# Six local attention layers: the engines' loop written out, with constants in place of registers

### What does this kernel compute?

```python
def attn_layer(x, Wqkv, qs, ksc, Wo):
    qkv = x @ Wqkv                       # 16 heads of 64
    q, k, v = jnp.split(qkv, 3, -1)
    ...
    q = l2norm(q) * qs
    k = l2norm(k) * ksc
    q = q * cos * scale + rotate_half(q) * sin * scale
    k = k * cos * inv + rotate_half(k) * sin * inv
    out = local_attention(q, k, v)       # windows of 32, each sees itself and the one before
    return out.transpose(0, 2, 1, 3).reshape(b, n, INNER) @ Wo

for i in range(DEPTH):                   # DEPTH = 6
    x = attn_layer(shift_tokens(x), Wqkv[i], q_scale[i], k_scale[i], Wo[i]) + x
    x = ffn_layer(shift_tokens(x), ln_g[i], ln_b[i], W1[i], b1[i], W2[i], b2[i]) + x
```

### What does the change do?

On SyncE, GpSimd, TensorE, VectorE and ScalarE the `Fori` of the local layers becomes a Python loop. The body is emitted five times (six on SyncE), and semaphore values and the row addresses of the weights in memory are constants. The increments of `sync_turn` and `vector_turn` in this block, which sit ahead of instructions that followed a wait on a register value, are left out. The rest of the program keeps its loops.

```diff
--- before.py
+++ after.py
@@ -1884,19 +1884,15 @@
 
 def l1f_sync(sp, k):
     sp.wait_ge(k.res, RES["l1f"])
-    with sp.Fori(0, DEPTH) as i:
+    for i in range(0, DEPTH):
         sp.wait_ge(k.l_tab, i + FREE)
-        sp.sem_inc(k.sync_turn, 1)
         sp.dma_start(k.l_scales[:], k.d.lscales[bass.ds(i, 1), :].to_broadcast([P, 2 * LD])).then_inc(k.l_scales_ld, 16)
         sp.wait_ge(k.l_v_psum, 2 * NB * i + FREE)
-        sp.sem_inc(k.sync_turn, 1)
         sp.dma_start(k.wqkv[:], k.d.lqkv[bass.ds(i * P, P), :]).then_inc(k.l_qkv_ld, 16)
         sp.wait_ge(k.l_y_psum, NB * i + FREE)
-        sp.sem_inc(k.sync_turn, 1)
         sp.dma_start(k.l_wo[:], k.d.lwo[bass.ds(i * INNER, INNER), :].rearrange("(c p) d -> p c d", p=P))\
           .then_inc(k.l_wo_ld, 16)
         sp.wait_ge(k.l_fres, 2 * i + FREE)
-        sp.sem_inc(k.sync_turn, 1)
         sp.dma_start(k.l_w1[:], k.d.lw1[bass.ds(i * P, P), :]).then_inc(k.l_f_ld, 16)
         sp.dma_start(k.l_w2[:, 0:2, :], k.d.lw2[bass.ds(i * FI, 2 * P), :].rearrange("(c p) d -> p c d", p=P))\
           .then_inc(k.l_f_ld, 16)
@@ -1928,7 +1924,7 @@
                 rotated(i, n, t)
 
     layer(0, [0])
-    with pool.Fori(0, DEPTH - 1) as i:
+    for i in range(0, DEPTH - 1):
         layer(i, range(1, NB + 1))
     layer(DEPTH - 1, range(1, NB))
 
@@ -2188,7 +2184,7 @@
             transposes(NB, 1, 1, 1)
 
     layer(0, True, False)
-    with pe.Fori(0, DEPTH - 1) as i:
+    for i in range(0, DEPTH - 1):
         layer(i, False, False)
     layer(DEPTH - 1, False, True)
 
@@ -2219,7 +2215,6 @@
                 dve.wait_ge(k.l_v_psum, i * (2 * NB) + 2 * n + FREE)
             at = n % NB
             dve.wait_ge(k.l_fres, 2 * i + (2 * (n // NB) + at // 2 - 1) + FREE)
-            dve.sem_inc(k.vector_turn, 1)
             dve.tensor_copy(k.xs_n[low, :], k.rT[low, at * S:(at + 1) * S])
             dve.tensor_copy(k.xs_n[high, 1:S], k.rT[high, at * S:(at + 1) * S - 1]).then_inc(k.l_xs, 1)
 
@@ -2393,7 +2386,7 @@
 
     tables(0)
     layer(0, True, False)
-    with dve.Fori(0, DEPTH - 1) as i:
+    for i in range(0, DEPTH - 1):
         layer(i, False, False)
     layer(DEPTH - 1, False, True)
     dve.wait_ge(k.l_fres, DEPTH * 2 + FREE)
@@ -2538,7 +2531,7 @@
                     transposes(NB, 1, x, g)
 
     layer(0, True, False)
-    with act.Fori(0, DEPTH - 1) as i:
+    for i in range(0, DEPTH - 1):
         layer(i, False, False)
     layer(DEPTH - 1, False, True)
 
```

### Where does the old version spend its time?

The page is one execution under the profiler, slowest core; times in us unless marked ns, Lnnn a source line. Parts: engine busy times, 40 slices in busy tenths (PEclk is TensorE's granted clock), DMA queues, the critical chain, the costliest instruction groups (busy, mean ns, idle before and its releaser), DMA issues.

```text
span 4134.0 us, 61789 instructions
## 1 busy us (share of the span) xinstructions
PE 3360.2 (81%) x20027; PEld 2141.6 (52%) x20027; DVE 2214.0 (54%) x5410; ACT 2119.7 (51%) x4353; POOL 623.3 (15%) x414
## 2 busy tenths in 40 slices
PE   6999999998766687787887887878858888278887
PEld 4666666665434365464564664655633333146665
DVE  3666656663333564664655646647536665743332
ACT  4545545553444465565664564655734666143333
POOL 1010100000000431332423314314211110000000
PEclk8999999999877888898898898889978999587778
DMA  1000000000001000000000000000002110000000
GB/s 58 12 6 8 12 6 12 8 4 16 28 8 34 1 15 8 7 16 12 1 16 12 1 16 12 3 19 9 1 18 33 26 28 5 5 26 2 2 0 26
DMA packets 41556, 55.04 MB, mean 13 GB/s; under 512 B 6653, under 2 KB 35081, under 8 KB 40425
## 3 DMA queue, kind: packets, MB, share of 16 engines
q1 hardware_dynamic: 41032, 51.64, 4.8%
q10 hardware_dynamic: 288, 0.46, 0.1%
HBM read 41.41 MB, written 0.52 MB: 10 GB/s over the span
## 4 chain that ended last, share of the span: by engine, by line
PE 37%; DVE 12%; ACT 10%; issue 8%; POOL 1%; ACTq 0%; SPq 0%; DVEq 0%; DMA 0%; POOLq 0%
PE psum L1991 3%; PE psum L283 3%; PE psum L1292 3%; PE psum L263 2%; ACT shared L2434 2%; PE psum L2033 2%; PE psum L2069 2%; PE psum L2057 2%; ACT shared L2420 2%; DVE shared L2238 2%; PE psum L2012 2%; PE psum L1240 2%; PE psum L2047 2%; PE psum L2071 1%; PE psum L2000 1%
## 5 line engine op out<-in xcount | busy, mean ns | idle before, releaser
L2434 ACT ACTIVATE shared<-shared 128x128 f32<-128x128 f32 (+1 forms) x768 | 383.2, 502 | 123.8 <-DVE shared L2273 122.8
L2268 DVE CUSTOM_DVE_ANT_0 shared<-psum,const 128x128 f32<-128x128 f32 (+1 forms) x768 | 204.0, 303 | 362.5 <-PE psum L2049 355.5
L1919 POOL TENSOR_TENSOR shared<-shared 128x1024 f32<-128x1024 f32 x96 | 225.8, 2352 | 1075.4 <-DVE shared L2238 707.1
L2443 ACT ACTIVATE shared<-psum 128x384 f32<-128x384 f32 x384 | 186.7, 486 | 290.2 <-PE psum L2057 290.2
L853 ACT ACTIVATE shared<-psum 128x512 f32<-128x512 f32 (+1 forms) x256 | 140.3, 548 | 365.4 <-PE psum L663 365.4
L750 DVE CUSTOM_DVE_ANT_0 shared<-psum,shared 128x1024 f32<-128x1024 f32 (+1 forms) x256 | 243.3, 988 | 149.8 <-PE psum L643 149.8
L1389 DVE TENSOR_REDUCE shared<-psum 128x1 f32<-128x1024 f32 (+1 forms) x256 | 243.5, 986 | 104.7 <-PE psum L1240 101.1
L1482 ACT ACTIVATE shared<-psum 128x512 f32<-128x512 f32 (+1 forms) x448 | 228.9, 570 | 93.1 <-PE psum L1251 92.7
L1991 PE MATMUL psum<-shared 128*128 128x512 f32 x384 | 233.0, 739 | 43.7 <-DVE shared L2238 37.5
L643 PE MATMUL psum<-shared 64*128 64x512 f32 (+1 forms) x1024 | 252.0, 532 | 18.7 <-DVE shared L742 16.2
L663 PE MATMUL psum<-ident,shared 128*128 128x128 f32 (+1 forms) x1664 | 243.5, 282 | 8.6 <-DVE shared L765 7.7
(11 more groups left out here) (326 smaller groups left out, 7243.8 us busy)
## 6 DMA issues: line engine op xcount, KB each, us to landing
shared<-in_lqkv SPq DMA_DIRECT2D x6, 1536.0 KB, 6.5
shared<-shared SPq DMA_DIRECT2D x366, 25.0 KB
shared<-in_w SPq DMA_DIRECT2D x32, 193.0 KB, 2.4
shared<-in_mask_i SPq DMA_DIRECT2D x4, 800.5 KB, 4.0
shared<-in_ctx SPq DMA_DIRECT2D x4, 768.0 KB
shared<-in_lwo SPq DMA_DIRECT2D x6, 512.0 KB, 3.9
shared<-in_w1e SPq DMA_DIRECT2D x18, 129.0 KB, 2.1
shared<-in_w2e SPq DMA_DIRECT2D x18, 128.0 KB, 2.1
```

The lines of the kernel that those rows point to most:

```text
L1919: pool.tensor_tensor(k.qk_tok[:, x], k.rot1[:, x], k.rot2[:, x], ALU.add).then_inc(k.l_added, 1)
L2434: out = act.activation(k.l_probs[:, h % 4, o:o + w], k.l_masked[:, h % 4, c:c + w], ACT.Exp, bias=k.l_nmax[:, h % 4, t:t + 1], scale=k.l_r ...
```

### How long did it take before?

| | us |
|---|---|
| time, median of 3 (lowest, highest) | 4116.4 (4106.52, 4118.19) |
| the profiled execution: its time / its span | 4135.82 / 4134.0 |
| TensorE matmul busy (share of the span) | 3360.2 (81%) |
| TensorE weight load busy | 2141.6 (52%) |
| VectorE busy | 2214.0 (54%) |
| ScalarE busy | 2119.7 (51%) |
| GpSimd busy | 623.3 (15%) |

### What happened to the run time?

Run time went down by 1.3%.

| | before | after |
|---|---|---|
| time, median (lowest, highest), us | 4116.4 (4106.5, 4118.2), 4 runs | 4060.3 (4049.3, 4067.0), 4 runs |
| the profiled execution: its time / its span, us | 4135.8 / 4134.0 | 4067.0 / 4064.9 |
| its granted TensorE clock | 0.886 | 0.895 |

The ratio of after to before is 0.9866, 95% interval 0.9837 to 0.9895: 56 us faster. The two profiled executions differ by 69 us, because that of before ran 19.4 us above its kernel's median and that of after 6.6 us above. All of these 69 us lie in the local layers: from the first shifted copy of the block to its last addition 1719.8 us became 1649.8 us.

What follows compares the result with a forecast made beforehand. TensorE was taken to bound the local layers, busy 164 to 168 us of each 209 to 212 us stretch. Savings of 60, 8 and 7 us made 75 us, giving 4041 us, 4005 to 4080 us in 8 of 10 cases.

Steps and rivals of the forecast that it cites:

- Comparing the looped layers with the sixth, which was straight already: Local layers: the sixth, outside the loop, takes 196 us per stretch against 209 to 212; writing out saves 13 to 16.
- 6.4 us at each of four jumps: TensorE at the loop's jump back: late first scores and slower work up to the second scores cost 6.4 us each.
- 8 us or so in each layer from registers computed ahead of waits: Within a looped local layer: the rest of the 13 to 16 us, from registers computed ahead of waits.
- The gaps pull the clock down: Looped local layers: gaps lower TensorE's granted clock, 0.89 and 0.87 against 0.94 in the sixth; within the 8 us.
- Five tails of 74 us: Local layers, first-half to second-half copy: perhaps 1 to 2 us less each, 7 us together, not compared like with like.
- The first iteration, 8 us: First pass of the local-layer loop: it lacks the jump but has the remaining cost, so 8 us less.
- The turn increments and SyncE's loop are off the path: Local layers: the turn increments and SyncE's loop were said not to lie on the path; no saving was counted.
- The rival, that code run once comes too slowly and stalls five times a layer: Written-out local layers: stalls of some 4 us add 100 us less the 75 us, 4141 us; chance of slower 0.03.
- The sum of 75 us: Local layers: four stretches 60 us, first iteration 8 us and five tails 7 us, together 75 us less.

### Why was the prediction right, and where its sizes were off?

The main cause has two parts of about the same size. First, in the loop TensorE, VectorE and ScalarE each jump back four times to code that has to be brought in: TensorE's closing branch stands for 4.95 to 5.21 us when taken and 0.08 us when not. With TensorE, VectorE, ScalarE and GpSimd straight but every register operation kept the kernel took 4088.1 us against 4114.4 us, 26 us less; with the loops kept and their jumps announced an iteration ahead it took 4092.4 us, 22 us less, and TensorE's branch 0.35 to 0.48 us. Second, constants in place of registers, with VectorE's turn increments (70 a layer, each a semaphore instruction ahead of work) left out, give the other 30 us, within the layers, and mostly through VectorE and ScalarE: with registers and increments on VectorE alone the kernel took 4080.0 us, with registers on ScalarE alone 4077.3 us, against 4060.3 us with none. How VectorE's 20 us divide between registers and increments was not measured.

The Trainium skill, page "Runtime: NRT & Kernel Launch", section "Instruction fetch mechanics", says that a taken branch whose target lies outside the small window of instructions on hand has to wait for a fetch. The traces agree: 4.95 to 5.21 us on TensorE, and 0.35 to 0.48 us once the jump is announced.

Point by point:

- **Comparing the looped layers with the sixth, which was straight already.** A written-out layer was put at 13 to 16 us less per stretch, which runs from the copy of a layer's second half to that of the next layer's first half. Right: 209.3 to 212.6 us became 191.5 to 195.7 us, and four stretches gave 69 us in the traces where 60 us were forecast.
- **6.4 us at each of four jumps, 26 us.** Right in kind and size: with all engines straight and every register operation kept, 26 us (17 to 35 us by the interval). But the 6.4 us were read from TensorE alone. With TensorE alone written out the kernel took 4108.6 us against 4114.4 us, only 6 us less, while VectorE and ScalarE still jumped. The gap in front of TensorE's first scores was not the whole price.
- **8 us or so in each layer from registers computed ahead of waits.** Right in kind, too large in size: about 30 us over five layers, 6 us each, and the increments are in these 30 us. The prediction did not say on which engine. TensorE bounds the stretch, but its own registers hardly matter: with TensorE alone looped 48 of a layer's 64 heads took 161.3 us, against 160.1 us with constants everywhere and 170.1 us with registers on all but TensorE. By the records the change takes 800 register operations of 32 ns from TensorE, 710 of 40 ns from VectorE and 795 of 35 ns from ScalarE. The number is alike. What differs is, first, what came in their place: 330 more semaphore instructions of 51 ns on TensorE, and its transposes behind ScalarE start 135 ns after the semaphore with constants, 45 ns with registers, its scores 43 ns instead of 119; ScalarE got 120 more of 17 ns, and its squares behind the projections start after 23 ns instead of 101 ns. Second, VectorE and ScalarE hand each head's scores on to TensorE, so that each delay of theirs lies in its chain; that is argued from the order of the work, not measured by itself. Registers on GpSimd alone were not measured.
- **The gaps pull the clock down.** Half right. The looped stretches had 0.87 to 0.88 and the written-out ones 0.92 to 0.96. But the clock alone does not make the gain: over the whole run the kernels with registers on VectorE or ScalarE alone were granted 0.888 to 0.893, the kernel before beside them 0.887 to 0.891, and they were 36 to 39 us faster. The kernel after was granted 0.892 to 0.897; whether a part of its last 17 to 20 us comes with that clock is not shown.
- **Five tails of 74 us (from first-half copy to second-half copy), 7 us less.** This step failed. The five gave 1.6 us in the traces (370.1 to 368.5 us), and the sixth, which the prediction left out, took 9.2 us more, so that all six together grew by 7.5 us. In the loop they ran at a granted clock of 0.88 to 0.89; after the change one ran at 0.80 (78.5 us) and the last, whose code did not change but for the increments, at 0.76 (76.3 us against 67.1 us). Why the clock was lower there is not shown. In the other six kernels the last tail took 67.1 to 69.9 us, so the 9.2 us are not shown to come from the change.
- **The first iteration, 8 us.** Right: 7.2 us.
- **The turn increments and SyncE's loop are off the path.** Not shown, and for the increments doubtful. The sixth layer, which had constants in both kernels and the increments only before, took 161.2 us for 48 heads in both; but its stretch had a clock of 0.94 before and 0.92 after. In two kernels where that clock was 0.91, it took 163.9 us with the increments and 161.7 us without. And where VectorE waited for scores, its masked maximum started 162 to 169 ns (medians) after their semaphore rose with the increments, and within 20 ns of it without. No run takes the increments out alone. SyncE's loop was kept in the straight kernel with registers; no run isolates it.
- **The rival, that code run once comes too slowly and stalls five times a layer.** It did not happen: no gap like that at the jump stands at any boundary after the change, and the longest idle time of TensorE's weight loads without a cause shown, inside the layers, is 3.32 us, as it was before.
- **The sum of 75 us.** The traces differ by 69 us, the medians by 56 us. By the medians, the jumps were sized well (26 us); the mis-sized terms are the registers within the layers and the tails, together 49 us in the sum and about 30 us measured. The rows were read from one execution at 4135.8 us, 19.4 us above the median of its kernel, with a granted clock of 0.886, the low end of what 24 other runs had (0.886 to 0.894); that of the kernel after lay 6.6 us above its own median, which is the 13 us between traces and medians. Whether the slower execution also widened the difference between looped and straight stretches, from which the forecast was made, is not shown, as there is no second trace of the kernel before.

### What carries over to other kernels?

When a trace holds the same work once in a loop and once written out, lay the two side by side before anything else. Then compare the execution that the trace shows with the median: here it lay 19.4 us above, and the forecast read from it came out 19 us too low. A loop whose body is long pays for the code at each taken branch, 5 us here; announcing the branch at the head of the body gave most of that back without writing anything out (22 of 26 us). Constants, with VectorE's increments left out, gave about as much again, on VectorE and ScalarE and hardly on TensorE, the busiest one. When two things are taken out of one engine's stream together, as registers and increments here, a run for each is needed to say which one paid.

### What did the runs show that was not expected?

- The taken branch back to the head of the body held TensorE for 4.95 to 5.21 us, VectorE's next instruction of the loop for 2.8 to 3.0 us and ScalarE's for 3.5 to 4.1 us, but GpSimd's, with a short body, for only 0.24 to 0.28 us. The Trainium skill, page "Advanced Engine Details and Errata", section "Control Flow Timing", gives about 108 ns for a compare-and-branch. The trace differs: TensorE's took 83 ns when not taken and some fifty times that when taken, and the measurement decides.
- The gains do not add up. Writing out TensorE alone gave 6 us, leaving TensorE alone in its loop cost 35 us. Registers and increments on VectorE alone cost 20 us, registers on ScalarE alone 17 us, and both on all engines 28 us.
- The same tail took 70.4 to 79.0 us over the kernels, roughly by the clock that it was granted: 70.4 us at 0.93, 74.0 us at 0.89, 79.0 us at 0.78. The relation is loose: 70.7 us also occurred at 0.90.
- Constants are not cheaper everywhere. TensorE's transposes behind ScalarE started 135 ns after the semaphore with constants and 45 ns with registers; its scores (43 against 119 ns) and ScalarE's squares behind the projections went the other way, the squares with 23 ns for constants and 101 ns for registers.
